# Products without a reader in the tensor engine's waits at four stages of a two-layer block

## The edit

A helper issues products whose result nobody reads. It is called at eight places of TensorE's program. In the first block it issues 22 products before `sum_lists`, 9 after the second half of unit 0, and 8 after the last unit. In the scan it issues 3 before the first turns, 20 after them, and 6 after the last step. In the ternary block it issues 50 before the first turn of quantised tokens and 14 before the last part of the third tile. Each product has 512 columns of float16 and its own load of weights. It writes a PSUM bank that is free at that time. The call before `sum_lists` waits for a count that `sum_lists` itself waits for; the one at the third tile waits for `x3_ready`, which had its full count much earlier.

```diff
@@ -99,6 +99,12 @@
 
 def tiles_of(n):
     return [min(P, n - j * P) for j in range(-(-n // P))]
+
+
+def spin(nc, out, left, right, n):
+
+    for _ in range(n):
+        nc.tensor.matmul(out, left, right, start=True, stop=True)
 
 
 def attention_and_experts(nc, io, keep):
@@ -989,8 +995,11 @@
                 gate_up(0, m, 0, HALF)
                 gate_up(0, m, 1, HALF)
             down(0, SHARED, 0, first_unit=True)
+            pe.wait_ge(hid_ready, FH + 1)
+            spin(nc, up_ps[0][:, :], h_hi[:, 0, 0:P], h_hi[:, 0, :], 22)
             sum_lists()
             down(0, SHARED, 1, first_unit=True)
+            spin(nc, up_ps[0][:, :], h_hi[:, 0, 0:P], h_hi[:, 0, :], 9)
 
             n = rounds_of(pe)
             with pe.Fori(0, n * EXPERTS) as u:
@@ -1006,6 +1015,7 @@
             last = n * EXPERTS + 1
             pe.wait_ge(turned_in, n * (EXPERTS * 16 * len(ROUTED)) + 16 * len(SHARED))
             unit(last, SHARED, last_unit=True)
+            spin(nc, up_ps[0][:, :], h_hi[:, 0, 0:P], h_hi[:, 0, :], 8)
 
         @block.vector
         def _(dve):
@@ -1503,8 +1513,11 @@
                     mm = T.transpose(turn_ps[i % 4][:, k * P:(k + 1) * P], xc[:, t, k * P:(k + 1) * P], ident[:, :])
                 mm.then_inc(xc_turned, 1)
 
+            idle_ps = step_ps[1][1][:, :]
+            spin(nc, idle_ps, conv_hi[:, 0, 0:P], conv_hi[:, 0, :], 3)
             for i in range(len(UPPER)):
                 turn(i)
+            spin(nc, idle_ps, conv_hi[:, 0, 0:P], conv_hi[:, 0, :], 20)
             pe.wait_ge(bias_in, 4 * 16)
             pe.wait_ge(cols_in, 4 * 16)
 
@@ -1552,6 +1565,7 @@
                 mm.then_inc(stepped, 1)
 
             steps(pe, one, lambda s: turn(len(UPPER) + s))
+            spin(nc, turn_ps[0][:, :], conv_hi[:, 0, 0:P], conv_hi[:, 0, :], 6)
 
         @block.vector
         def _(dve):
@@ -1840,6 +1854,8 @@
                 for k in range(KC):
                     mm = T.transpose(ps[:, k * P:(k + 1) * P], stack[:, t, k, :], ident[:, :])
                 mm.then_inc(stack_turned, 1)
+            conv_hi = keep["conv_hi"]
+            spin(nc, gu_ps[2][:, :], conv_hi[:, 0, 0:P], conv_hi[:, 0, :], 50)
             pe.wait_ge(ident_ready, 1)
 
             def turn_q(t):
@@ -1887,6 +1903,9 @@
                 pe.wait_ge(q_cm_ready, t + 1)
                 for i, (c, n) in enumerate(PARTS):
                     g = 3 * t + i
+                    if g == 8:
+                        pe.wait_ge(x3_ready, NT)
+                        spin(nc, y_ps[:, :], conv_hi[:, 0, 0:P], conv_hi[:, 0, :], 14)
                     if g >= 2:
                         pe.wait_ge(h_ready, g - 1)
                     for w, ps in ((w1, gu_ps[2 * (g % 2)]), (w2, gu_ps[2 * (g % 2) + 1])):
```

## The computation

```python
x = x + _L0_conv_ref(_ln_c(x), ...)                       # attention over 256 positions
t = _to_tokens(x)
t = t + _L0_ffn_ref(_ln_t(t), ...)                        # 16 experts, top 4, and a shared one
x = _from_tokens(t, x)
x = x + _L1_conv_ref(_ln_c(x), L1_conv_W, L1_conv_b)      # scan over rows, down and up
t = _to_tokens(x)
t = t + _L1_ffn_ref(_ln_t(t), L1_ffn_w1, L1_ffn_w2, L1_ffn_w3)   # ternary network
x = _from_tokens(t, x)

# the experts
gate, up = jnp.split(jnp.einsum('th,ehi->eti', x, gate_up_proj), 2, axis=-1)
h = jax.nn.silu(gate) * up
routed = jnp.einsum('te,eth->th', aff, jnp.einsum('eti,eih->eth', h, down_proj))

# one step of the scan (the rows down, then up again)
new = jax.nn.relu(jnp.einsum('oc,ncw->now', Wm, carry) + bb) + x

# a layer of the ternary network: tokens and weights are rounded
xn = _rmsnorm(x)
y = jnp.einsum('bsd,hd->bsh', act_quant(xn), weight_quant(w))
out = bitlinear(silu(bitlinear(x, w1)) * bitlinear(x, w2), w3)
```

## The kernel as it stood

| what | value |
|---|---|
| time, median of 3 runs | 993.5 us (988.69 to 993.65) |
| profiled execution, span | 990.2 us |
| TensorE busy with products | 924.9 us (93%) |
| VectorE, ScalarE, GpSimd busy | 636.5 us, 543.1 us, 149.4 us |
| unit 0, the sum of lists, start of the first expert | about 91 us, 156.40 us, 173.97 us |
| last expert product; scan; ternary block | 806.6 us; 809.2 to 885.0 us; 885 us to the end |
| TensorE waits: before the first turn in the ternary network | 11.5 us, from 893.6 us |
| before the sum of lists; before the first expert | 6.1 us; 2.6 us |
| before the first step of the scan; before the third tile's last part | 3.6 us; 3.9 us |
| one float16 product of 512 columns at the full clock | the next one starts 0.216 us later |

### One profiled run, no edit

One profiled execution on the slowest core, in us unless ns is written; L12 is line 12 of the kernel. 1 busy time (PEld: TensorE's weight loads), 2 busy tenths in 40 slices (PEclk: granted clock), 3 DMA queues, 4 the chain that ended last, 5 costly groups with the idle time before them and its releaser, 6 DMA issues. The chain is left out here.

```text
span 990.2 us, 20477 instructions
## 1 busy us (share of the span) xinstructions
PE 924.9 (93%) x7568; PEld 609.5 (62%) x7569; DVE 636.5 (64%) x1299; ACT 543.1 (55%) x857; POOL 149.4 (15%) x174
## 2 busy tenths in 40 slices
PE   5998996999999999999999999999999969984897
PEld 4545543667866766866777767777774438762453
DVE  5388786547755545655556755655674985667776
ACT  3685776456754545654556655655663303233775
POOL 0000101101220220120211120121114731002000
PEclk9999998999999999999999999999999998997999
DMA  8870656777877566686568767866877620000001
GB/s 279 272 259 1 244 168 162 238 222 235 272 249 219 183 216 217 233 247 220 197 214 272 242 232 222 258 227 216 271 231 265 184 82 3 4 3 1 1 22 65
DMA packets 165566, 181.93 MB, mean 184 GB/s; under 512 B 54769, under 2 KB 133105, under 8 KB 165522
## 3 DMA queue, kind: packets, MB, share of 16 engines
q1 hardware_dynamic: 152882, 147.35, 46.7%
q0 software_dynamic: 9936, 32.12, 9.9%
q10 hardware_dynamic: 2704, 1.87, 0.6%
HBM read 155.09 MB, written 14.68 MB: 171 GB/s over the span
## 5 line engine op out<-in xcount | busy, mean ns | idle before, releaser
L1094 DVE SCALAR_TENSOR_TENSOR w_lo<-raw_first,w_hi 128x1024 f16<-128x1024 f32 x144 | 172.7, 1219 | 52.6 <-ACT w_hi L585 52.6
L852 PE MATMUL pa<-x,w_hi 128*128 128x256 f16 (+2 forms) x576 | 171.2, 297 | 3.7 <-DMA x<-early 2.6
L853 PE MATMUL pa<-x,w_hi 128*128 128x256 f16 (+2 forms) x576 | 171.3, 297 | 0.0
L854 PE MATMUL pa<-x,w_lo 128*128 128x256 f16 (+2 forms) x576 | 171.2, 297 | 0.0
L852 PE MATMUL pb<-x,w_hi 128*128 128x256 f16 (+2 forms) x576 | 170.6, 296 | 0.0
L853 PE MATMUL pb<-x,w_hi 128*128 128x256 f16 (+2 forms) x576 | 170.6, 296 | 0.0
L854 PE MATMUL pb<-x,w_lo 128*128 128x256 f16 (+2 forms) x576 | 170.6, 296 | 0.0
L1101 DVE SCALAR_TENSOR_TENSOR between<-pb,between 128x320 f32<-128x320 f32 (+1 forms) x144 | 74.0, 514 | 131.9 <-ACT between L589 131.9
L585 ACT ACTIVATE w_hi<-raw_first 128x1024 f16<-128x1024 f32 x144 | 147.8, 1050 | 14.3 <-PE pt L854 12.9
L1094 DVE SCALAR_TENSOR_TENSOR w_lo<-raw_last,w_hi 128x1024 f16<-128x1024 f32 x72 | 87.7, 1218 | 59.3 <-ACT w_hi L585 59.3
L593 ACT CAST early<-between 128x320 f16<-128x320 f32 (+1 forms) x144 | 68.4, 475 | 95.0 <-DVE between L1101 95.0
(11 more groups left out here) (292 smaller groups left out, 1606.3 us busy)
## 6 DMA issues: line engine op xcount, KB each, us to landing
raw_first<-in_gate_up SPq DMA_DIRECT2D x96, 512.0 KB, 4.9
raw_last<-in_gate_up SPq DMA_DIRECT2D x32, 512.0 KB, 4.0
raw_first<-in_down SPq DMA_DIRECT2D x32, 512.0 KB, 5.4
raw_last<-in_down SPq DMA_DIRECT2D x32, 512.0 KB, 3.6
chunks<-in_f SPq DMA_DIRECT2D x16, 704.0 KB, 5.6
slot_y<-chunks POOLq DMA_DIRECT2D x16, 512.0 KB, 3.3
chunks<-in_f SPq DMA_DIRECT2D x6, 768.0 KB, 4.6
raw_first<-in_sgate SPq DMA_DIRECT2D x6, 512.0 KB, 6.0
```

Source lines behind the costliest of these rows:

```text
L852: T.matmul(out, hi_a, hi_b, start=first, stop=False, **flags)
L853: T.matmul(out, hi_a, lo_b, start=False, stop=False, **flags)
L854: return T.matmul(out, lo_a, hi_b, start=False, stop=last, **flags)
L1094: V.scalar_tensor_tensor(w_lo[:, j % RING, c], raw[j % RING][:, c], W_SCALE, w_hi[:, j % RING, c], ALU.mult, ALU.subtract).then_inc(split_ ...
```

## Expected

TensorE was taken to bound the kernel through the experts, with other engines or the gather holding it around five long waits. The terms summed to 6.3 us, taken as 6.0, giving 987.5 us, range 983.5 to 992.0.

## Timing with the edit

The edit hardly moved the run time (-0.26%).

The changed kernel takes 990.42 us (median of 20 runs, 986.46 to 993.17), the kernel before 993.37 us (20 runs, 988.69 to 995.21). The ratio is 0.9974, with a 95% interval of 0.9962 to 0.9986: by the ratio 2.6 us are gained, where 6 were forecast.

A forecast was written before the change was run, and what follows sets the result against it.

The forecast's parts named there:

- It ends before each wait does, so it should delay nothing: All filled waits: at 0.216 us a product filler ends first, such as 9 making 1.9 of 2.6 us.
- the rival that the prediction named: Fillers outlast waits or the clock still falls in shorter idle stretches behind them: about 995 us; slower given 0.04.
- List sum, 1.5 us forecast: Before the sum of lists: 4.4 us become about 2.6; the gather then meets weight loads, leaving 1.5 us.
- the first expert's own term: First expert: 1.6 us on TensorE, nearly all turning into longer waiting for VectorE behind a late weight piece; 0.2 us gained.
- Scan, 2.1 us forecast: Scan: two steps at half speed offer 4.0 us, but turns wait for GpSimd's tiles, leaving 2.1 us.
- End of the scan, ternary start and third tile, 2.5 us forecast: After the scan: 0.1 us at its end, 1.2 at the ternary start limited by VectorE, 1.2 at the third tile.

The follow-up runs named there:

- its first part: The changed kernel with only the 22 products before the list sum and the 9 before the first expert, all later fillers out; ratio 1.0002 to the kernel before.
- the late fillers alone: The changed kernel without the 22 and the 9, keeping the 8, 3, 20, 6, 50 and 14; ratio 0.9959, timed again 0.9956.

## Looking back

### Why the prediction was right in direction and wrong in size

The main cause: the nine products in front of the experts' loop also stand in front of TensorE's own control instructions, two register loads and a branch to code that has to be fetched. They make these come 1.9 us later, and the first expert starts 2.9 us later than without them, which is most of the 3.4 us that the scan and the ternary network gain. Put alone into the kernel before, these nine made it 0.36% slower, by 3.6 us. The change is 0.26% faster, by 2.6 us, where 6.0 us were forecast. The measured median of 990.42 us lies inside the range of 983.5 to 992.0 us, but the range allowed for smaller gains and not for this delay, so that is in part luck.

**"It ends before each wait does, so it should delay nothing": wrong at the first expert.** The prediction read the 2.6 us before the first expert as a wait for gathered tokens, since the trace names that DMA, and forecast a gain of 0.2 us there. It was two waits at once, and the other one set the start. While it waited for tokens, TensorE also had to get through its control instructions. In the kernel before, the branch at the loop's start ended 2.4 us behind the start of unit 0's last product and the first expert's product came 0.6 us after that; with the nine it ended 5.3 us behind and the product came 0.5 us after that. From unit 0's last product to the first expert's first one took 2.55 to 3.20 us in all nine traces without filler there, and 5.5 to 5.9 us in all four of the changed kernel or its first part, although the tokens came earlier. It is not the rival that the prediction named, fillers that outlast their waits: in the profiled execution the nine were through 3.47 us before the first expert's product.

| between unit 0 and the loop | from last to next product, us | ratio to before |
|---|---|---|
| nothing (before) | 3.01, 3.09 | 1, 0.9994 |
| nothing, all other fillers | 2.82, 2.55 | 0.9938, 0.9966 |
| nine of 512 columns, all other fillers (the change) | 5.79, 5.81, 5.52 | 0.9974, 0.9973, 0.9978 |
| nine of 16 columns, all other fillers | 6.19 | 0.9996 |
| nine alone | 5.99 | 1.0036 |
| eighteen alone | 8.72 | 1.0060 |
| register load first, then nine, all other fillers | 3.52, 3.49 | 0.9938, 0.9950 |

The 0.9974 has the interval 0.9962 to 0.9986, the nine alone 1.0014 to 1.0058, the eighteen 1.0039 to 1.0081; the register load first 0.9911 to 0.9965, and 0.9932 to 0.9968 when timed again. Three of these rows rule out the rivals. Nine products of almost no length cost as much as nine long ones, so it is not their work. The nine of 16 columns moved ahead of the list sum, with the loop's code at the same position, they cost nothing (2.91 us, ratio 0.9955), so it is not where the code lies. With the load of the number of rounds ahead of them the nine long ones cost 0.6 us (3.5 against 2.9 on average), so what counts is what they hold back.

Why number counts and not length is in the trace of the control instructions. The load of the number of rounds starts 3.65 us ahead of unit 0's last product in all eleven traces with no filler ahead of it, 3.43 us ahead with one product of 16 columns, 3.22 with two of 512, 1.71 with nine of either width, and 0.24 us behind it with eighteen. That is one unit 0 product, 0.216 us, for each filler product whatever its width. So TensorE's control instructions start while a fixed number of products is still to run (an estimate, 3.65 us over 0.216 us a product: 17), and each filler takes one of these places. This is 1.9 of the 2.9 us. The rest is the branch itself: it took 4.84 to 5.42 us in the six traces with nine products before the load and 3.62 to 4.10 in the nine with none. What makes it longer stays open; with two products it took 4.82 us as well, and with one 3.74.

"Runtime: NRT & Kernel Launch" of the Trainium skill, section "Instruction fetch mechanics", says that a taken branch outside the pages at hand forces a fetch of the target page before execution goes on. The trace agrees, with one 16 KB packet of code during the branch in each kernel and 2.8 to 3.8 us from it to the first product.

**List sum, 1.5 us forecast: the mechanism was right up to the first expert, then the gain was not kept.** The sum's clock held, and the sum's result was read 3.24 us behind its start instead of 4.62. (Over all traces it was 3.2 us with the 22 and 4.6 to 5.0 without.) Behind it, unit 0's second half now waits 0.45 us for VectorE's weight split. From unit 0's first half to the first expert's first product it is 22.9 us on average (22.56 to 23.21, five traces with the 22 and nothing behind unit 0) against 24.15 (four traces without either): 1.3 us. But the first expert then lasts 41.4 to 45.4 us against 41.3 to 43.4, because TensorE meets VectorE, which meets a weight piece, or it waits for code. Both together are 66.0 us (five traces) against 66.3 (four), with a spread of several microseconds. The prediction had named this sink, VectorE behind a late weight piece, for the first expert's own term only; it can swallow what arrives there early. The 1.3 us are shown; what of them reaches the end is not. With the nine and the 22 the two stretches make 67.25 us (four traces), so these places lose about 1.0 us together where 1.7 were to be gained.

**Scan, 2.1 us forecast: the right mechanism, sized on one trace.** That trace was a bad case. From the scan's first row to its last, six traces without the later fillers took 65.01 to 67.54 us, 66.05 on average; fourteen with them took 64.6 to 65.4, 65.0 on average. That is 1.1 us; the trace of before had 67.54. It had 8.6 us at half clock from the scan's first row on, the other five 3.4 to 6.2 us, and the fourteen with filler none. The fall of the clock comes at another moment in each execution, and with filler the scan ran at 2.4 GHz each time.

**End of the scan, ternary start and third tile, 2.5 us forecast: right.** From the scan's last row to the last turn five of the six traces without filler there took 101.0 to 101.7 us and the sixth 100.3 (101.2 on average), and all fourteen with it 98.8 to 99.0: 2.3 us. As forecast, VectorE's gating product takes over at the ternary start (before: 1.10 us idle in front of it; after: it starts at once behind VectorE's own scales). The claim that the filler ends before the wait failed here too: in six of the fourteen traces the 50 products took longer than 10.8 us, as the clock was at half for part of them, and the first turn came 0.2 to 0.8 us late. That cost nothing: all fourteen have the same 98.8 to 99.0 us.

The sum of what was measured is 1.1 + 2.3 - 1.0 = 2.4 us, against 2.6 by the ratio, whose interval is 1.4 to 3.8 us.

**The best version.** With the load of the number of rounds ahead of the nine products the kernel took 987.10 us (ratio 0.9950, interval 0.9932 to 0.9968) beside 990.72 us (0.9978) for the change on the same chip. The intervals overlap slightly, and kernels without the nine, or with the late fillers alone (988.18 us, 0.9956), can't be told from it. Any of the three beats the kernel before.

### What to carry to other kernels

Filler is right where the engine waits for data and nothing else. In front of a loop, a branch or a register load it stands ahead of the engine's own control instructions and sets them back by its number, not its length; do those first, or leave that wait empty. When the profile puts such a wait down to a DMA, look at the control instructions and the code packets in it as well. Read the clock's price from several traces, since where it falls differs from one execution to the next, and follow each gain to the next engine that waits for weights.

### What the runs showed that was not expected

- The number of filler products counted, not their length: nine of 16 columns and nine of 512 both made the first expert start 5.5 to 6.2 us behind unit 0's last product, one of 16 columns 2.8 us. Each product set the register load behind it back by 0.216 us.
- A wait put down to a DMA hid a branch of 4.08 us that ended at nearly the same time.
- The attention stage, which the change does not touch, ended unit 0's first half anywhere between 149.4 and 154.7 us in twenty traces. The three traces in which the granted clock stayed at 2.4 GHz up to there gave 149.4 to 150.3 us; the other seventeen, with stretches at 1.2 GHz near 15, 25 or 82 us, gave 151.2 to 154.7; 29 filler products in four waits there did not keep it up (152.57 us). Two microseconds between two single profiles say nothing about such a change.
- The experts' loop from the second expert on took 590.24 us in ten traces and up to 592.06 in the others, whatever stood before it.
